# Pacing the indirect gathers of an edge-attention stage: in pairs, on VectorE's values and TensorE's sums

### What is the reference?

```python
def _L0_gnn_ref(h, efeat, src, dst, Wq, Wk, Wv, W1, b1, W2, b2, Wo, bo):
    Q, K, V = ((h @ W).reshape(n, H, HD) for W in (Wq, Wk, Wv))          # n = 3125, H = 8, HD = 32
    score = jnp.einsum('ehd,ehd->eh', Q[dst], K[src]) / np.sqrt(HD)
    score = score + jax.nn.relu(efeat @ W1 + b1) @ W2 + b2
    m = jax.ops.segment_max(score, dst, num_segments=n)
    ex = jnp.exp(score - m[dst])
    denom = jax.ops.segment_sum(ex, dst, num_segments=n)
    alpha = ex / denom[dst]
    out = jax.ops.segment_sum(alpha[:, :, None] * V[src], dst, num_segments=n)
    return out.reshape(n, D) @ Wo + bo
```

### What was edited?

Before, the four gathers of a quad waited one by one: for `vals` of round W, for the first product of round W + AHEAD, for the sum of round W + AHEAD, and for the one-hot matrix of round W + 1. After, the first two of a quad follow one wait, for `vals` of round W, and the last two follow one wait, for TensorE's fourth sum per destination of round W. The two other waits, and the empty instruction behind each, are gone; nothing else differs.

```diff
                         W = (G - 2) * NQ + q
-                        paced = ((vals_ready, W + 1), (prod_ready, 2 * (W + AHEAD) + 1),
-                                 (sc_ready, W + AHEAD + 1), (hot_ready, W + 2))
+                        paced = ((vals_ready, W + 1), (out_done, QT * (W + 1)))
                         for t in range(q * QT, (q + 1) * QT):
-                            if not isinstance(G, int) or G > 1:
-                                pool.wait_ge(*paced[t % QT])
+                            if t % 2 == 0 and (not isinstance(G, int) or G > 1):
+                                pool.wait_ge(*paced[t % QT // 2])
                                 pool.nop(nofuse=True)
                             pool.indirect_dma_start(kv[p][:, t, :], None, K.kv_d,
```

### What does the profiler show before the change?

The page is one execution under the profiler, slowest core; times in us unless marked ns, Lnnn a source line. Parts: engine busy times, 40 slices in busy tenths (PEclk is TensorE's granted clock), DMA queues, the critical chain, the costliest instruction groups (busy, mean ns, idle before and its releaser), DMA issues. The chain is left out here.

```text
span 3144.2 us, 62466 instructions
## 1 busy us (share of the span) xinstructions
PE 2530.0 (80%) x18415; PEld 1853.1 (59%) x18415; DVE 2302.8 (73%) x4036; ACT 1277.4 (41%) x2919; POOL 1474.0 (47%) x1363
## 2 busy tenths in 40 slices
PE   0795999999999999999463999678989999967058
PEld 0453565565565566555342556468989989966035
DVE  8554888888888888888463776688999998937601
ACT  0342555555555555555020111264544444533011
POOL 4686777777777777774333080250000000034251
PEclk9997999999999999999775999888999999988579
DMA  6327999999999999996223432100000000011040
GB/s 156 72 83 213 274 270 270 269 263 264 271 268 270 269 263 267 265 268 195 46 84 99 131 103 75 49 22 14 11 10 12 9 12 9 11 48 48 25 136 27
DMA packets 252155, 428.59 MB, mean 136 GB/s; under 512 B 58711, under 2 KB 162496, under 8 KB 251875
## 3 DMA queue, kind: packets, MB, share of 16 engines
q0 software_dynamic: 91920, 235.61, 27.3%
q1 hardware_dynamic: 156736, 185.86, 20.5%
q10 hardware_dynamic: 3344, 5.11, 0.5%
HBM read 508.04 MB, written 155.53 MB: 211 GB/s over the span
## 5 line engine op out<-in xcount | busy, mean ns | idle before, releaser
L1111 POOL DMA_INDIRECT edge_kv<-scratch_kv,edge_idx x784 | 897.5, 1145 | 286.8 <-issue 180.1
L1455 PE MATMUL edge_ps_o<-edge_vals,edge_onehot 128*128 128x264 f32 x1568 | 439.3, 403 | 24.8 <-ACT edge_rows L1320 16.4
L2893 PE MATMUL msg_ps_o<-all_fp,msg_at 125*123 125x256 bf16 x3375 | 435.6, 277 | 20.4 <-ACT msg_at L2946 16.8
L1320 ACT ACTIVATE edge_rows<-edge_ps_o 128x264 f32<-128x264 f32 x784 | 292.2, 392 | 291.5 <-PE edge_ps_o L1455 278.7
L1136 DVE TENSOR_TENSOR edge_prod<-edge_ps_q,edge_kv 128x512 f32<-128x512 f32 x392 | 257.5, 687 | 193.5 <-PE edge_ps_q L1370 177.9
L2893 PEld LDWEIGHTS msg_ps_o<-all_fp,msg_at 125*123 125x123 bf16 x3375 | 372.3, 137 | 26.7 <-ACT msg_at L2946 19.9
L1455 PEld LDWEIGHTS edge_ps_o<-edge_vals,edge_onehot 128*128 128x128 f32 x1568 | 259.0, 189 | 188.4 <-ACT edge_rows L1320 136.5
L1245 ACT ACTIVATE edge_hid<-edge_ps_h,edge_b 128x512 f32<-128x512 f32 x392 | 247.9, 685 | 177.8 <-PE edge_ps_h L1339 177.8
L2918 POOL TENSOR_TENSOR msg_x<-msg_x,msg_b 125x256 f32<-125x256 f32 x25 | 29.6, 1184 | 613.4 <-PE msg_ps_n L2869 613.4
L1370 PE MATMUL edge_ps_q<-edge_qw,edge_slots 128*128 128x256 bf16 x2352 | 294.2, 276 | 22.8 <-DMA edge_qw<-scratch_qc 22.4
L1370 PEld LDWEIGHTS edge_ps_q<-edge_qw,edge_slots 128*128 128x128 bf16 x2352 | 216.8, 99 | 133.0 <-issue 96.3
(11 more groups left out here) (525 smaller groups left out, 4272.2 us busy)
## 6 DMA issues: line engine op xcount, KB each, us to landing
edge_qw<-scratch_qc SPq DMA_DIRECT2D x980, 192.0 KB
scratch_part<-edge_rows SPq DMA_DIRECT2D x196, 396.0 KB
scratch_part<-edge_rows SPq DMA_DIRECT2D x196, 132.0 KB
edge_ef<-in_edge_t_dram SPq DMA_DIRECT2D x98, 256.0 KB, 5.3
edge_sgb<-scratch_seg SPq DMA_DIRECT2D x98, 256.0 KB, 5.8
ffn_w<-in_L_ffn_w_dram SPq DMA_DIRECT2D x18, 1024.0 KB
edge_kv<-scratch_kv,edge_idx POOLq DMA_INDIRECT x784
scratch_kv<-tab_kvrow SPq DMA_DIRECT2D x25, 250.0 KB
```

Of the source, the lines that this page charges most:

```text
L1111: pool.indirect_dma_start(kv[p][:, t, :], None, K.kv_d, bass.IndirectOffsetOnAxis(ap=idx[p][:, t:t + 1], axis=0)).then_inc(rows_in[p][q], 16)
L1320: act.activation(rows[q % 2][:, t, :], ps_o[t % 2][:, 0:RW], ACT.Copy).then_inc(row_ready, 1)
L1455: pe.matmul(ps_o[t % 2][:, 0:RW], onehot[q % 2][:, t, :], vals[q % 2][:, t, :], start=True, stop=True).then_inc(out_done, 1)
L2893: m = pe.matmul(ps_o[gl % 3][0:GR, 0:D], at[gl % 3][:, h, :], K.fp[:, h, k, :], start=h == 0 and k == 0, stop=h == NT - 1 and k == 2)
```

### How fast was the old version?

| | |
|---|---|
| time, median of 3 | 3155.3 us (3149.84 to 3155.63) |
| profiled execution, its own time | 3146.04 us |
| its span | 3144.2 us |
| TensorE matmul busy | 2530.0 us (80%) |
| VectorE busy | 2302.8 us (73%) |
| ScalarE busy | 1277.4 us (41%) |
| GpSimd busy | 1474.0 us (47%) |
| the gathers (L1111), 784 of them | 897.5 us busy |

### What was predicted before the run?

The prediction took TensorE to pace the edge stage; a gain of at most 13 us from window waits against a likely change of 0 to +5 us was taken as +1 us, giving 3156 us, range 3140 to 3178 us.

### Faster or slower?

About level: a run takes 0.41% less time than it did.

| | before | after |
|---|---|---|
| time, median of 8 runs each | 3156.01 us (3149.84 to 3159.88) | 3141.61 us (3140.11 to 3147.24) |
| ratio after / before, 95% interval | | 0.9959 (0.9948 to 0.997) |
| profiled execution's own time | 3146.04 us | 3147.88 us |

The change makes the kernel faster by 0.41%; by the interval that is 9 to 16 us of 3156. The two profiled executions are no fair pair for whole times: that of before lies 10 us under its median and that of after 6 us over its own. What they show well is the edge stage.

What follows compares the result with a forecast made beforehand.

Steps and rivals of the forecast that it cites:

- What bounds the stage: Edge stage: TensorE sets the pace, busy 279 of every 300 us; no row shows anybody waiting for gathered rows.
- GpSimd's time is worth nothing: Edge stage: GpSimd's stretched gather time should shrink, but the round does not wait for GpSimd, busy 228 of 300 us.
- the stretch that the prediction put down to the multiplication alone: GpSimd's gathers in the edge stage: 0.95 us each, up to 1.99 us where overlapping VectorE's multiplication by the exponents.
- The multiplication itself: VectorE's multiplication by the exponents, edge stage: takes 1210 to 1231 ns whatever the gathers do.
- What the pause does to the DMA engines: Hidden-layer rounds: second pair waits, then crowds the next, shorter rounds, in which windows must land; likely change 0 to +5 us.
- some 3 us: Rounds with hidden-layer products: how much longer the second gather pair waits for TensorE's four sums.
- The size: Whole edge stage: gain at most 9.4 us of window waits times 196/145, 13 us; likely 0 to +5, taken +1 us.
- the strongest way to the faster side: Edge stage: window loads get through, their wait vanishes, time 3143 us; faster by over 0.2% given chance 0.26.
- two gaps per quad: Gathers of a quad, edge stage: two gaps let the window loads through, so their wait vanishes; time 3143 us.

### Why was the prediction wrong?

**The main cause.** TensorE paces the edge stage, and before the change it stood at the query products of one round in every two groups until the query window had landed: 18 times in 900 us, 9.4 us. The window load shares the DMA engines, busy 0.95 of the time, with the gathers. The change holds the third gather of a quad until TensorE's fourth sum, the window lands in time, and the wait shrinks to 2.0 us (3 times); the kernel went from 3156.01 to 3141.61 us, ratio 0.9959 (0.9948 to 0.997). Two things show it. With SyncE's loads of segment numbers (512 KB per group) left out, the unchanged kernel had no window wait and took 3140.85 us, and the changed one took 3140.77: nothing was left to gain. And with only the third gather's wait moved to TensorE's fourth sum the kernel took 3143.65 us, where the unchanged one measured beside it took 3153.48, with 2.1 us of window wait.

**What bounds the stage: right.** The prediction said that TensorE sets the pace and that nobody waits for gathered rows. In the steady stretch TensorE's busy time rose from 279.2 to 280.2 of 300 us, and VectorE still waits 124.1 of 900 us for it.

**GpSimd's time is worth nothing: right.** The prediction expected shorter gathers and no gain from them. The mean gather over the whole span fell from 1145 to 1091 ns. But the unchanged kernel with less DMA traffic became as fast with gathers of 1155 ns in the steady stretch, and the kernel whose second gather alone lost its wait stayed at 3155.55 us.

The Trainium skill, "GPSIMD Engine Reference", section "1. Specifications", says that GpSimd's SBUF interface is shared with VectorE and that they contend when VectorE reads two SBUF inputs. The traces agree in part. From 400 to 1300 us a gather takes 0.95 us in the median alone; beside VectorE's multiplication by the exponents, of two SBUF tensors, up to 1.37 us; beside the slot marks that follow it, of two SBUF tensors too, 1.32 to 1.43 us; and beside both 1.41 to 1.99 us. Beside the one-hot matrix, also formed of two SBUF tensors, it stays at 0.94 to 0.95 us. So the stretch that the prediction put down to the multiplication alone comes from the slot marks as well. The multiplication itself stays at 1.21 to 1.24 us, as the prediction said.

**What the pause does to the DMA engines: wrong, in direction.** This is the step that failed. The prediction saw that the second pair would wait in the rounds with hidden-layer products, and concluded that it would then crowd the next, shorter rounds, just when the windows must land; it took this for a loss of 0 to 5 us. The pause is there (54 times in 900 us, 1.7 us on average, at most 2.6, and not "some 3 us"), and the gathers behind it do follow at 1.25 us intervals. But what matters is what is still to be moved when the window load is issued. At the end of the issue of the window that TensorE waited for, the last three gathers had ended theirs 3.1, 1.8 and 0.6 us earlier before the change, and 5.9, 2.5 and 1.2 us earlier after it; gather data asked for and not yet moved fell from 488 to 288 KB (the next 256 KB are asked for 0.9 us later before the change, and at once after it). SyncE's own loads, edge features and segment numbers, which are issued just ahead of the window in the same queue, had got further too. The table gives means over the 18 such rounds from 400 to 1300 us, read from the packets and landing events of the traces; the first two columns are what moved between the end of the window's issue and its first packet:

| kernel | SyncE's own loads | gathers | issue to landing | window wait, 900 us |
|---|---|---|---|---|
| unchanged | 433 KB | 264 KB | 6.92 us | 9.4 us |
| changed | 256 KB | 183 KB | 6.14 us | 2.0 us |
| only the third gather on TensorE's fourth sum | 280 KB | 198 KB | 6.15 us | 2.1 us |
| pairs, the second on VectorE's sum | 438 KB | 261 KB | 6.95 us | 10.4 us |
| unchanged, without segment loads | 202 KB | 252 KB | 5.68 us | none |

The kernels that gain are those whose window has less in front of it and lands sooner. The prediction reasoned about how crowded a round is; the row to ask was which transfers are in front of the one that TensorE waits for, and most of these were SyncE's own.

The Trainium skill, "DMA: Bandwidth & Descriptors", section "Queues, rings and completion order", says that each DMA engine takes turns between the queues that have work for it, a packet at a time. The traces agree as far as they go: before the change, from the window's first packet to its landing the gathers moved 623 KB and SyncE's queue 494 KB, so both queues move side by side. Which packet goes ahead of which on one engine is not shown. That gathers held back let SyncE's loads through sooner is shown by the two kernels that differ from the unchanged one in gather waits alone and whose window lands 0.8 us sooner; that it happens by such turns is inferred.

**It is this pause, not pairs and not any pause.** With the pairs kept and the second pair on VectorE's sum, the pause was up to 1.8 us long and the time 3154.52 us (the unchanged kernel beside it: 3153.48), with 10.4 us of window wait. With four separate waits and only the third on TensorE's sum it was 3143.65. In the first of these the last three gathers stood 3.1, 1.8 and 0.6 us ahead of the window, as in the unchanged kernel; in the second 5.7, 2.5 and 1.2 us. The pauses on VectorE's sum were also shorter (39.3 us in 900, against 91.9 in the changed kernel).

**The size.** The prediction put the most that could be gained at 9.4 us of waits in 900 us, times 196/145 for the whole stage, 13 us, and named 3143 us as the strongest way to the faster side. The measured time fits that: the medians differ by 14.4 us, and the interval of the ratio stands for 9 to 16 us. The prediction failed in taking this for the less likely way, and in expecting +1 us. The reason that it gave for the faster side, two gaps per quad, was half right: one wait moved, that of the third gather, brings most of the gain, and the second gather's wait taken away brings none (3155.55 us). In the profiled executions the window waits of the whole stage fell from 22.4 to 12.1 us, 10.3 us, of which 7.4 us lie between 400 and 1300 us.

**What stays open.** How the gain of 14.4 us adds up. From the first exponents to the last the profiled edge stage is 5.9 us shorter after the change; from there to the end of the span the profile after is 5.3 us longer (1665.5 against 1660.2 us), most of it in the stages that follow. The profiled execution before is the fastest of that kernel, so the others may have lost more in the edge stage; no profile shows it. A profile of the kernel whose second gather alone was freed shows one way in which a window wait can cost more than itself (below); no profile of the unchanged kernel shows it in the steady stretch, so that it happens there is not shown.

### What carries over to other kernels?

When a load that the pacing engine waits for shares busy DMA engines with transfers that have slack, ask what is still to be moved when that load is issued, in its own queue and in the others. Here rows that are fetched three rounds ahead could be held back to an event of the pacing engine at no cost that shows, and one wait moved was worth more than waits removed. To find out whether such a wait is the cause, take away other traffic from both kernels and see whether the gap between them closes; then look whether the edit also moved the issue of the load. And where a load has two branches, find out which one moves data before measuring from it.

### What was not expected of the hardware?

A wait of 1.3 us cost about 3. In the profile of the kernel whose second gather alone lost its wait, two of the 18 window waits were followed by a lower granted clock of TensorE. One of them, in TensorE's timeline and in windows of 1 us (columns: start and length; each engine's busy us; granted clock, DMA share, GB/s):

```profile
666.32 0.33 PE L1377 MATMUL edge_ps_m<-all_ident,edge_ex 128*128 128x128 f32 x1 [0.68 <-ACT edge_ex L1256]
666.58 1.13 PE L1339 MATMUL edge_ps_h<-edge_ef,edge_w 64*128 64x512 f32 x4
669.03 2.48 PE L1370 MATMUL edge_ps_q<-edge_qw,edge_slots 128*128 128x256 bf16 x12 [1.32 <-DMA edge_qw<-scratch_qc]
```
```profile
668.00:669.00 1.00, 0.00 (x0) 0.00 (x0) 1.00 (x2) 1.00 (x2) 0.65 (x1) 1.00 1.05 387
669.00:670.00 1.00, 0.97 (x6) 0.75 (x7) 0.99 (x2) 0.98 (x2) 1.00 (x1) 0.67 1.12 259
670.00:671.00 1.00, 1.00 (x7) 0.70 (x5) 0.69 (x1) 0.31 (x1) 0.70 (x2) 0.50 1.06 232
671.00:672.00 1.00, 1.00 (x7) 0.93 (x6) 0.45 (x1) 0.00 (x0) 0.98 (x2) 0.50 1.02 245
672.00:673.00 1.00, 1.00 (x7) 1.00 (x7) 0.97 (x2) 0.00 (x0) 0.84 (x2) 0.62 0.99 361
673.00:674.00 1.00, 1.00 (x7) 0.59 (x7) 1.00 (x2) 0.89 (x3) 0.69 (x2) 1.00 1.08 397
```

TensorE stood 0.68 us for the exponents and 1.32 us for the window, and then ran for some 3 us at a granted clock of 0.50, which is its lower level of 1.2 GHz; the same twelve products took 2.48 us where they take 1.48 us at 1.00. Two groups took 52.04 us there, 2.8 us over the undisturbed 49.27. The other such wait, of 1.17 us, stands in a pair of groups of 52.57 us.
